# A two-layer recurrent-memory kernel: another order of the second layer's calls on all engines, step-size sums from half the products, last roots on fewer columns

## The chip, the cores and the metric

The kernel runs on one core of one Trainium2 chip. The metric is the device time of the program in microseconds (us). TensorE (PE) does matmuls and transposes, VectorE (DVE), ScalarE (ACT) and GpSimd (POOL) do elementwise work, SyncE (SP) issues the transfers. Each engine works through its own list of instructions in order, and semaphores order the engines among each other.

## The reference, cut to what matters

Sixteen sequences of 256 tokens with 128 channels go through two layers, each `x + attn(norm(x)) * silu(ffn(norm(x)))`. Layer 0 is softmax attention with a mixture of experts; it is not touched. Layer 1 is a test-time memory: for each sequence and head a small two-matrix net (8 to 32 to 8) gets one gradient step and is then read with the queries.

```
keys   = rmsnorm(split(x_n @ W_K)); values = split(x_n @ W_V); q = rmsnorm(split(x_n @ W_Q))
alpha, theta, eta = sigmoid(...)                 # theta * MAX_LR weighs the error of each token
grads  = clip(memory_grad(keys, values, theta))  # two layers, gelu, root mean square norm
new_W  = (1 - mean_t(alpha)) * W + mean_t(eta) * 0 - grads
out    = memory_forward(q, new_W);  g = silu(moe(xn));  x = x + out * g
```

The means over tokens of alpha and eta are the step sizes that the change speaks of.

## The kernel before, in words

All sixteen sequences of layer 0 run first (up to about 455 us), and the head of layer 1 overlaps with their end. In layer 1 every engine has a function `turn2(i)` that lists its calls for one turn by hand, and it runs once per turn. In one turn each engine works on several neighbouring sequences at different stages; the letters o, n, g, k, f name them. Below, m is the sequence whose gradient DVE computes in the turn. The order of the work is this list alone: an engine whose next call waits does nothing else.

What one turn does, by functions (the lines are those of the profile):

- DVE: `gate_hidden` (L2066, four per turn, multiplies the router's gates into the expert activations `actT`), `keep_blocks` (L2025, `gm`), `gate_queries` (L2111), `second_sums` (L2092), `read_sums` (L2033 to L2036), `roots` (L1945 and eleven small instructions of one Newton iteration, reciprocal roots of 129 columns at a time), `keys_queries` (L1957), `read_projections` (L1893), `new_weights` (L2044 to L2059), `gates` (L1911 to L1922), `gradient` (L1988 to L2006, ends in `dh`), `bells` (L1968), `first_sums` (L1976 multiplies `h1` and `kmv`, both in SBUF, then L1978 reduces), `sum_squares` (L1930), `gate_output` (L2073), `pick2` (L385 to L1903), `hidden_gradient` (L2016), `add_queries` (L2101, L2103), `finite` (L2081, L2085).
- POOL: `slopes` (L670, two halves after `bells`), `weigh_projections` (L646, `prow`), `targets` (L663, `kmv`), `repeat_gates` (L655, `thx`), `update2` (L676).
- ACT: three loads of function tables per turn (L1474, L1513, L1490), the gelus of 1024 columns `keys_gelu`, `tokens_gelu`, `queries_gelu` (L1490, L1497, L1592), `projection_squares` (L1460), `kqT_copy` (L1483), `first_copy` and `first_squares` (L1528, L1536, L1537), `gradient_copy` (L1563), `up_gelu` (L1546), `normalise2` (L1433).
- PE: `project` (L1011), nine `down` calls (L1198), five `up` calls (L1049), `turn_kq` (L1078), `hidden_keys` and `hidden_queries` (L1017), `first_output` (L1087), `turn_gradient` (L985), `turn_first` (L1095), `back` (L1125), `gradient_1` (L1153), `gradient_0` (L1163), `total` (L1174, L1177), `before_gelu` (L1138), `spread_gates` (L1064).

The path from one sequence's keys to `first_sums` goes through all engines: DVE `keys_queries`, PE `turn_kq`, ACT `kqT_copy`, PE `hidden_keys`, ACT `keys_gelu`, PE `first_output`, ACT `first_copy`, PE `turn_first`, ACT `first_squares`, DVE `first_sums`. The path of the gradient is DVE `gradient`, PE `turn_gradient`, ACT `gradient_copy`, PE `back`, DVE `hidden_gradient`, PE `gradient_0`, DVE `keep_blocks`, ACT `gradient_squares`, PE `total`, DVE `read_sums`, `roots`, `new_weights`.

SP stores the outputs and resets two small tiles by DMA in the background; its list is not touched. The first turns of layer 1 are written out ahead of the loops, as a head; four turns on DVE also carry a piece of `layer_stats` for the last four sequences.

## Time and profile before

| | us |
|---|---|
| median of 3 runs (876.54 to 878.4) | 878.08 |
| the profiled execution itself | 876.63 |
| its span in the trace | 874.5 |
| PE, DVE, ACT, POOL busy in it | 772.6, 657.2, 553.2, 362.9 |

The page gives busy time, the span in 40 slices, the chain of work that ended last and the costliest groups. The traces can also be read as a timeline (start, duration, engine, line, operation, tiles, count, and in brackets the idle time before it with what ended it). In layer 1 the turns repeat, so that one turn from the start of one `keep_blocks` to the next is the unit to read.

### The profile page before, as it was taken

What the parts mean: (1) busy time and instruction counts of PE and PEld (TensorE: products, weight loads), DVE (VectorE), ACT (ScalarE), POOL (GpSimd) and SP (SyncE); (2) the same over time, 40 slices, a digit from 0 to 9 for tenths busy, and PEclk for the clock granted to TensorE, in tenths of its full rate; (3) what the DMA queues carried; (4) which work ended last, traced back from release to release, by engine and by line L of the source; (5) the groups of instructions that cost most, each with busy time, mean ns of one, the idle gap of its engine ahead of it and who ended that gap; (6) DMA issues with size and microseconds to landing.
All of it is one profiled execution on the core that took longest, in us unless ns stands there. A gap on an engine that the chain in (4) does not pass through costs nothing.

```text
span 874.5 us, 17822 instructions
## 1 busy us (share of the span) xinstructions
PE 772.6 (88%) x6064; PEld 563.7 (64%) x6064; DVE 657.2 (75%) x1807; ACT 553.2 (63%) x915; POOL 362.9 (41%) x332
## 2 busy tenths in 40 slices
PE   0779999999999999999886999898999999999873
PEld 0666777777777777777654666566666666666652
DVE  7655667677677677776757778878888888888775
ACT  1234555555555555555468777788888888877751
POOL 4445766676667666676421222222212222222220
PEclk9658999999999999999989999999999999999976
DMA  7212212222122212221111000000000000000000
GB/s 244 98 73 74 98 57 92 98 98 90 60 97 99 79 69 98 99 97 50 50 55 46 0 11 23 7 16 22 22 22 22 22 22 22 23 10 19 22 7 18
DMA packets 19335, 48.79 MB, mean 56 GB/s; under 512 B 1712, under 2 KB 14512, under 8 KB 14896
## 3 DMA queue, kind: packets, MB, share of 16 engines
q1 hardware_dynamic: 18960, 47.39, 15.3%
q8 instruction: 50, 0.82, 0.4%
q10 hardware_dynamic: 288, 0.28, 0.2%
q14 instruction: 37, 0.30, 0.1%
HBM read 40.06 MB, written 2.36 MB: 49 GB/s over the span
## 4 chain that ended last, share of the span: by engine, by line
PE 47%; DVE 32%; issue 10%; ACT 5%; POOL 4%; DVEq 1%; DMA 0%; POOLq 0%; ACTq 0%
PE psum L835 7%; DVE mneg L1785 5%; PE psum L793 5%; PE psum L1049 4%; PE psum L880 4%; POOL xm L602 3%; DVE actT L2066 3%; PE psum L876 3%; PE psum L804 3%; PE psum L877 2%; PE psum L878 2%; DVE hh L1976 2%; PE psum L821 1%; PE psum L762 1%; PE psum L775 1%
## 5 line engine op out<-in xcount | busy, mean ns | idle before, releaser
L606 POOL TENSOR_TENSOR xm<-xhl,masks 128x512 fp32r<-128x512 f32 x128 | 160.3, 1280 | 89.3 <-PE psum L878 85.3
L1785 DVE TENSOR_REDUCE mneg<-psum 128x4 fp32r<-128x1024 f32 x128 | 156.7, 1224 | 48.1 <-PE psum L793 46.8
L1361 ACT ACTIVATE pT<-psum 128x1024 f32<-128x1024 f32 x128 | 130.8, 1022 | 96.0 <-PE psum L804 94.1
L602 POOL TENSOR_TENSOR xm<-masks,yT 128x512 f32<-128x512 f32 x64 | 80.5, 1278 | 67.8 <-PE psum L880 62.0
L670 POOL TENSOR_TENSOR slope<-slope,bell 128x512 f32<-128x512 f32 x32 | 39.9, 1267 | 107.8 <-DVE bell L1968 107.8
L793 PE MATMUL psum<-kst,qst 32*128 32x256 f32 x512 | 67.4, 338 | 15.0 <-DVE mneg L1785 10.2
L1049 PE MATMUL psum<-xnTs,wF 128*128 128x256 f32 x288 | 75.4, 392 | 0.5 <-ACT aTq L1592 0.2
L793 PEld LDWEIGHTS psum<-kst,qst 32*128 32x128 f32 x512 | 42.5, 194 | 50.1 <-issue 37.6
L1198 PE MATMUL psum<-actT,wF 128*128 128x256 f32 x288 | 74.2, 390 | 0.0
L804 PE MATMUL psum<-qst,kst 32*128 32x256 f32 x512 | 66.4, 333 | 2.8 <-ACT pT L1361 2.8
L835 PE MATMUL psum<-pT,v 128*32 128x256 f32 x1024 | 65.6, 384 | 0.2
L880 PE MATMUL psum<-xm,wT 128*128 128x256 f32 x256 | 65.8, 390 | 0.0
L676 POOL TENSOR_TENSOR x_all<-x_all,y 128x256 f32<-128x256 f32 x16 | 11.6, 727 | 115.1 <-DVE y L2111 115.1
L1049 PEld LDWEIGHTS psum<-xnTs,wF 128*128 128x128 f32 x288 | 51.0, 194 | 11.5 <-ACT actT L1546 5.2
L1198 PEld LDWEIGHTS psum<-actT,wF 128*128 128x128 f32 x288 | 52.1, 193 | 9.8 <-issue 5.1
L880 PEld LDWEIGHTS psum<-xm,wT 128*128 128x128 f32 x256 | 46.0, 193 | 6.8 <-issue 0.4
L1546 ACT ACTIVATE actT<-psum 128x512 f32<-128x512 f32 (+1 forms) x80 | 43.4, 548 | 8.7 <-PE psum L1049 8.0
L1775 DVE SCALAR_TENSOR_TENSOR kst<-psum,cst,khi 128x1024 fp32r<-128x1024 f32 x16 | 20.6, 1285 | 37.5 <-ACT khi L1351 37.5
L804 PEld LDWEIGHTS psum<-qst,kst 32*128 32x128 f32 x512 | 42.1, 190 | 6.6 <-issue 5.0
L2066 DVE TENSOR_TENSOR actT<-psum,actT 128x512 f32<-128x512 f32 x64 | 41.4, 682 | 1.3 <-PE psum L1064 1.1
L663 POOL TENSOR_TENSOR kmv<-kq,pro 128x256 f32<-128x256 f32 x16 | 11.7, 730 | 72.6 <-DVE kq L1957 68.2
L876 PE MATMUL psum<-xm,we_hi 128*128 128x256 f32 x128 | 41.8, 326 | 0.0
(240 smaller groups left out, 1965.6 us busy)
## 6 DMA issues: line engine op xcount, KB each, us to landing
masks<-mask_rows SPq DMA_DIRECT2D x32, 1024.0 KB, 4.7
nwf<-vec SPq DMA_DIRECT2D x16, 192.0 KB, 2.2
x_all<-in_L_attn_x SPq DMA_DIRECT2D x4, 512.0 KB, 7.5
hz<-zeros SPq DMA_DIRECT2D x16, 128.0 KB, 2.0
out<-x_all SPq DMA_DIRECT2D x16, 128.0 KB, 1.8
wF<-weights SPq DMA_DIRECT2D x1, 1152.0 KB, 6.5
wT<-weights SPq DMA_DIRECT2D x1, 1088.0 KB, 8.6
cst<-consts SPq DMA_DIRECT2D x1, 834.5 KB, 6.6
```

Source lines behind the costliest of these rows:

```text
L602: pool.tensor_tensor(xm1[:, c % 2, :, :], masks[:, l, q, 2 * c:2 * c + 2, :], yT[:, n % 2, :].unsqueeze(1).to_broadcast([P, 2, S]), ALU.mu ...
L606: ins = pool.tensor_tensor(xm0[:, c % 2, e2, :, :], xhl[:, n % NXB, :, :].bitcast(F32), masks[:, l, q, 2 * c + e2, :].unsqueeze(1).to_broa ...
L793: ins = nc.tensor.matmul(scr[:, 0, g2, t * S:t * S + S], qst[r:r + 32, a % NQ, j, t * P:t * P + P], kst[r:r + 32, a % NQ, j, :], start=Tru ...
L804: ins = nc.tensor.matmul(scr[:, 1, g2, t * S:t * S + S], kst[r:r + 32, e % NQ, j, t * P:t * P + P], qst[r:r + 32, e % NQ, j, :], start=Tru ...
L835: last = nc.tensor.matmul(oT[32 * g:32 * g + 32, j, :], v1[:, e % NV, H * c + NG * j + g, :], pT[:, (NU * e + 2 * j + 1 - g // 2) % NPT, g ...
L876: nc.tensor.matmul(pb[:, 0:S], we_hi[:, 2 * c + e2, :], xm0[:, c % 2, e2, 0, :], start=False, stop=False)
L880: last = nc.tensor.matmul(pb[:, 0:S], wT[:, T_EXP + E0 + 2 * c + e2, :], xm1[:, c % 2, e2, :], start=False, stop=end)
L1049: last = nc.tensor.matmul(ph[:, m % 2, c % 2 * S:c % 2 * S + S], wF[:, c, :], xnTs[:, k % NXT, :], start=True, stop=True)
L1198: last = nc.tensor.matmul(pf[:, 0:S], wF[:, T_DOWN - T_UP + c, :], actT[:, g % 2, c, :], start=(c == 0), stop=(c == NC1 - 1))
L1361: nc.scalar.activation(pT[:, (NU * e + u) % NPT, :, :, :].rearrange("p g c n -> p g (c n)"), scr[:, 1, :, :], ACT.Exp).then_inc(probs_read ...
L1785: dve.tensor_reduce(o, scr[:, 0, :, :].rearrange("p g (t n) -> p g t n", t=TT), AX_X, ALU.max, negate=True).then_inc(max_taken.sem, 1)
L2066: dve.tensor_tensor(a, ph[:, c % 2, :], a, ALU.mult).then_inc(gated.sem, 1)
```

## The change

Every `turn2` gets a new order, with the letters shifted by one turn, and the loops start one turn later; the calls that the head of PE needs for that are written out, and five calls leave the head of ACT for the first turn. On each engine the stages of a turn lie as many turns apart as before, save that some calls cross the turn's boundary. `repeat_gates` adds the two token halves on POOL, so that `total` needs one product per step size and not two. `roots` takes only the columns that are still needed: 65 and then 33 and 32 in the last three turns.

```diff
@@ gpsimd
-                    pool.tensor_copy(thx[:, :, :, :], th1[:, g % NTH, :, 0:2 * H].unsqueeze(3).to_broadcast([P, TT, 2 * H, HD])
-                                     ).then_inc(thx_ready.sem, 1)
+                    pool.tensor_tensor(thx[:, :, :], th1[:, g % NTH, 0, 0:2 * H].unsqueeze(2).to_broadcast([P, 2 * H, HD]),
+                                       th1[:, g % NTH, 1, 0:2 * H].unsqueeze(2).to_broadcast([P, 2 * H, HD]),
+                                       ALU.add).then_inc(thx_ready.sem, 1)
...
                 def turn2(i):
-                    o, k, f = i - 1, i + 2, i + 3
-                    weigh_projections(f)
-                    update2(o)
-                    repeat_gates(k)
-                    targets(f)
-                    slopes(k, 1)
-                    slopes(k, 0)
+                    q, n, g = i - 3, i, i + 1
+                    update2(q)
+                    repeat_gates(n)
+                    weigh_projections(g)
+                    targets(g)
+                    slopes(n, 1)
+                    slopes(n, 0)
@@ tensor
-                        for t in range(TT):
-                            nc.tensor.matmul(pg[:, GS + m:GS + m + 1], thx[:, t, m * H:m * H + H, :].rearrange("p h d -> p (h d)"),
-                                             cst[:, col:col + 1], start=(t == 0), stop=(t == TT - 1))
+                        nc.tensor.matmul(pg[:, GS + m:GS + m + 1], thx[:, m * H:m * H + H, :].rearrange("p h d -> p (h d)"),
+                                         cst[:, col:col + 1], start=True, stop=True)
...
+                    p, o, n, g, f = i - 2, i - 1, i, i + 1, i + 3
+                    down(o, 3)
...
+                    down(o, 6)
+                    turn_kq(g)
+                    down(o, 7)
+                    down(o, 8)
+                    hidden_keys(g)
+                    turn_new(o)
+                    first_output(g)
+                    hidden_queries(o)
+                    gradient_1(n)
+                    turn_gradient(n)
+                    turn_first(g)
+                    up(g, 0)
+                    up(g, 1)
+                    back(n)
+                    second_output(o)
+                    turn_gates(g)
+                    up(g, 2)
+                    turn_second(o)
+                    up(g, 3)
+                    up(g, 4)
+                    gradient_0(n)
+                    turn_gate(p)
+                    spread_gates(g, 0)
+                    turn_tokens2(f)
+                    spread_gates(g, 1)
+                    total(n)
+                    spread_gates(g, 2)
+                    spread_gates(g, 3)
+                    before_gelu(g)
+                    project(f)
+                    down(n, 0)
+                    down(n, 1)
+                    down(n, 2)
...
+                spread_gates(0, 0)
+                turn_tokens2(2)
+                spread_gates(0, 1)
+                spread_gates(0, 2)
+                spread_gates(0, 3)
+                before_gelu(0)
+                project(2)
+                for i in TURNS1[7:]:
@@ scalar
+                    p, o, n, g, k, f = i - 2, i - 1, i, i + 1, i + 2, i + 3
+                    first_copy(n)
+                    new_copy(p)
+                    queries_gelu(p)
+                    projection_squares(g)
+                    first_squares(n)
+                    gate_tanh2(p)
+                    gradient_copy(o)
+                    gate_inputs(g)
+                    up_gelu(n, 0)
+                    up_gelu(n, 1)
+                    second_copy(p)
+                    up_gelu(n, 2)
+                    second_output_copy(p)
+                    gates_copy(n)
+                    up_gelu(n, 3)
+                    up_gelu(n, 4)
+                    normalise2(f)
+                    second_squares(p)
+                    gradient_squares(o)
+                    tokens_copy2(k)
+                    router_exp(g)
+                    kept_weights(o)
+                    squared(n)
+                    bell_exp(n)
+                    scale_projections(k)
+                    error_function(n)
+                    kqT_copy(g)
+                    keys_gelu(g)
+                    tokens_gelu(n)
...
-                projection_squares(1)
...
-                first_copy(0)
-                gate_inputs(1)
                 normalise2(2)
-                up_gelu(0, 0)
-                first_squares(0)
-                up_gelu(0, 1)
-                normalise2(3)
-                up_gelu(0, 2)
@@ vector
-                    dve.scalar_tensor_tensor(out=xr[:, :], in0=ms[:, 0:NMS], scalar=1.0 / HD, in1=cst[:, C_EPS:C_EPS + NMS],
+                    c0 = R_KQ if here(k) else R_Z
+                    c1 = NMS if here(k - 1) else R_H if here(k - 2) else R_T
+                    dve.scalar_tensor_tensor(out=xr[:, c0:c1], in0=ms[:, c0:c1], scalar=1.0 / HD, in1=cst[:, C_EPS + c0:C_EPS + c1],
                                              op0=ALU.mult, op1=ALU.add).then_inc(rt.sem, rt.one())
...
-                    p, o, n, g, k, f = i - 2, i - 1, i, i + 1, i + 2, i + 3
-                    gate_hidden(g, 1)
-                    keep_blocks(n)
-                    gate_queries(p)
-                    second_sums(o)
-                    gate_hidden(g, 2)
-                    gate_hidden(g, 3)
-                    read_sums(n)
-                    roots(k)
...
-                    new_weights(n)
-                    gates(k)
-                    gradient(g)
-                    bells(g)
-                    first_sums(k)
...
-                    gate_hidden(k, 0)
+                    q, p, o, n, g, k = i - 3, i - 2, i - 1, i, i + 1, i + 2
+                    keep_blocks(o)
+                    gate_queries(q)
+                    second_sums(p)
+                    gate_hidden(n, 0)
+                    gate_hidden(n, 1)
+                    read_sums(o)
+                    gate_hidden(n, 2)
+                    gate_hidden(n, 3)
+                    roots(g)
+                    keys_queries(g)
+                    read_projections(k)
+                    new_weights(o)
+                    gradient(n)
+                    gates(g)
+                    bells(n)
+                    first_sums(g)
+                    gate_output(o)
+                    sum_squares(k)
+                    pick2(k)
+                    hidden_gradient(n)
+                    add_queries(p)
+                    finite(o)
```

In the head of DVE, `gate_hidden(0, 0)` moves behind the last statistics into the first turn.

## Rows read from the trace of the kernel before

**Rows 1.** Busy time by stretch: PE, PEld, DVE, ACT, POOL, then clock, DMA, GB/s.

```profile
640.00:736.00 96.00, 88.62 (x595) 61.08 (x592) 83.05 (x254) 80.11 (x145) 23.16 (x24) 1.00 0.06 22
```

**Rows 2.** Waits of DVE from 520 to 840 us: total, times, longest.

```profile
DVE hh L1976 <- ACT hh L1537: 20.1, 13, 2.0
```

**Rows 3.** Timeline: two successive starts of `keep_blocks` on DVE.

```profile
640.75 0.55 DVE L2025 TENSOR_TENSOR gm<-psum,cst 128x384 f32<-128x384 f32 x1
664.62 0.55 DVE L2025 TENSOR_TENSOR gm<-psum,cst 128x384 f32<-128x384 f32 x1
```

**Rows 4.** Timeline of DVE inside that turn.

```profile
641.87 1.28 DVE L2066 TENSOR_TENSOR actT<-psum,actT 128x512 f32<-128x512 f32 x2
643.49 0.30 DVE L1945 SCALAR_TENSOR_TENSOR xr<-ms,cst 128x129 f32<-128x129 f32 x1
650.80 0.17 DVE L1911 TENSOR_REDUCE rsm<-rex 128x2 f32<-128x32 f32 x1
653.58 0.43 DVE L2006 SCALAR_TENSOR_TENSOR dh<-du,cr 128x256 f32<-128x256 f32 x1
653.92 1.21 DVE L1968 TENSOR_TENSOR bell<-bell,psum 128x1024 f32<-128x1024 f32 x1
656.58 1.41 DVE L1976 TENSOR_TENSOR hh<-h,kmv 128x256 f32<-128x256 f32 x1 [1.45 <-ACT hh L1537]
```

**Rows 5.** Timeline of POOL in the same turn.

```profile
641.70 0.73 POOL L676 TENSOR_TENSOR x_all<-x_all,y 128x256 f32<-128x256 f32 x1 [6.64 <-DVE y L2111]
655.21 2.49 POOL L670 TENSOR_TENSOR slope<-slope,bell 128x512 f32<-128x512 f32 x2 [6.51 <-DVE bell L1968]
657.67 1.27 POOL L646 TENSOR_TENSOR prow<-pro,vec 128x512 f32<-128x512 f32 x1
```

**Rows 6.** Timeline: POOL and DVE at one early start of `roots`, and its last full one.

```profile
493.80 0.61 POOL L655 COPY thx<-th 128x512 f32<-128x512 f32 x1 [8.31 <-PE psum L1177]
494.07 0.49 DVE L1945 SCALAR_TENSOR_TENSOR xr<-ms,cst 128x129 f32<-128x129 f32 x1
833.96 0.29 DVE L1945 SCALAR_TENSOR_TENSOR xr<-ms,cst 128x129 f32<-128x129 f32 x1
```

**Rows 7.** Timeline of ACT: the steady turn, and one row of the head.

```profile
648.06 0.64 ACT L1460 ACTIVATE sq<-pro 128x512 f32<-128x512 f32 x1
648.76 0.60 ACT L1483 ACTIVATE kqT<-psum 128x512 f32<-128x512 f32 x1
649.38 1.28 ACT L1490 ACT_TABLE_LOAD   x1
650.67 1.02 ACT L1490 ACTIVATE aTk<-psum 128x1024 f32<-128x1024 f32 x1
655.89 0.38 ACT L1536 ACTIVATE h<-psum 128x256 f32<-128x256 f32 x1
...
462.20 0.87 ACT L1433 ACTIVATE xn<-x_all,shift,nrm 128x128 f32<-128x128 f32 x2
```

**Rows 8.** Timeline of PE in the steady turn.

```profile
644.36 1.77 PE L1011 MATMUL psum<-w_pro,xnTs 128*128 128x448 f32 x4
645.97 2.32 PE L1198 MATMUL psum<-actT,wF 128*128 128x256 f32 x10
651.84 1.13 PE L1017 MATMUL psum<-kqT,nwf 64*128 64x256 f32 x8 [0.55 <-ACT aTk L1490]
655.42 1.89 PE L1049 MATMUL psum<-xnTs,wF 128*128 128x256 f32 x8
661.99 1.09 PE L1163 MATMUL psum<-dh,kq 128*64 128x256 f32 x8
```

**Rows 9.** Timeline of DVE: a last Newton chain's ends, and one 32-column instruction.

```profile
852.98 0.30 DVE L1945 SCALAR_TENSOR_TENSOR xr<-ms,cst 128x129 f32<-128x129 f32 x1
856.53 0.22 DVE L2044 SCALAR_TENSOR_TENSOR cf<-rinv,xr,cst 128x1 f32<-128x1 f32 x1 [0.16 <-DVEq L1948]
...
651.76 0.18 DVE L1988 TENSOR_TENSOR wh<-ms,rinv 128x32 f32<-128x32 f32 x1
```

More of the change, by code:

```diff
@@ L420, in build @@
         kmv = sb("kmv", [P, 2, TT, D])
-        thx = sb("thx", [P, TT, 2 * H, HD])
+        thx = sb("thx", [P, 2 * H, HD])
         sel1 = sb("sel1", [P, NC1 - 1, P], F32R)
@@ L707, in _ @@
                 pool.memset(zeros[:, :, :], 0.0).then_inc(zeros_set, 1)
-                for i in TURNS1[5:]:
+                for i in TURNS1[7:]:
                     turn2(i)
@@ L1202, in turn2 @@
                 def turn2(i):
-                    o, n, g, k, f, h = i - 1, i, i + 1, i + 2, i + 3, i + 4
-                    gradient_1(g)
-                    spread_gates(k, 0)
-                    spread_gates(k, 1)
-                    turn_second(n)
-                    gradient_0(g)
-                    turn_gate(o)
-                    before_gelu(k)
-                    spread_gates(k, 2)
-                    spread_gates(k, 3)
-                    total(g)
-                    down(g, 0)
@@ L1215, in turn2 @@
-                    turn_tokens2(h)
-                    down(g, 1)
-                    down(g, 2)
-                    project(h)
-                    down(g, 3)
-                    down(g, 4)
-                    down(g, 5)
-                    down(g, 6)
-                    down(g, 7)
-                    turn_kq(f)
-                    down(g, 8)
-                    hidden_keys(f)
-                    turn_new(g)
-                    hidden_queries(g)
-                    first_output(f)
@@ L1230, in turn2 @@
-                    turn_gradient(k)
-                    up(f, 0)
-                    turn_first(f)
-                    up(f, 1)
-                    up(f, 2)
-                    turn_gates(f)
-                    up(f, 3)
-                    up(f, 4)
-                    back(k)
-                    second_output(g)
+                    p, o, n, g, f = i - 2, i - 1, i, i + 1, i + 3
+                    down(o, 3)
+                    down(o, 4)
+                    down(o, 5)
+                    down(o, 6)
@@ L1292, in _ @@
                 up(0, 4)
-                for i in TURNS1[5:]:
+                spread_gates(0, 0)
[5 more added lines that the diff above has]
+                project(2)
+                for i in TURNS1[7:]:
                     turn2(i)
@@ L1622, in turn2 @@
                 def turn2(i):
-                    o, n, g, k, f, j = i - 1, i, i + 1, i + 2, i + 3, i + 5
-                    gates_copy(g)
-                    up_gelu(g, 3)
-                    up_gelu(g, 4)
-                    router_exp(k)
-                    second_copy(o)
-                    second_output_copy(o)
-                    second_squares(o)
-                    gradient_squares(n)
-                    squared(g)
-                    bell_exp(g)
-                    tokens_copy2(f)
-                    error_function(g)
-                    scale_projections(f)
-                    kept_weights(n)
-                    projection_squares(f)
-                    kqT_copy(k)
-                    keys_gelu(k)
-                    tokens_gelu(g)
-                    new_copy(n)
-                    queries_gelu(n)
-                    first_copy(k)
-                    gate_tanh2(n)
-                    gradient_copy(g)
-                    gate_inputs(f)
-                    up_gelu(k, 0)
-                    first_squares(k)
-                    up_gelu(k, 1)
-                    normalise2(j)
-                    up_gelu(k, 2)
+                    p, o, n, g, k, f = i - 2, i - 1, i, i + 1, i + 2, i + 3
[28 more added lines that the diff above has]
+                    tokens_gelu(n)
                 z = B - 1
@@ L1679, in _ @@
                 attention_copy(z)
-                first_copy(0)
-                gate_inputs(1)
                 normalise2(2)
-                up_gelu(0, 0)
-                first_squares(0)
-                up_gelu(0, 1)
-                normalise2(3)
-                up_gelu(0, 2)
-                for i in TURNS1[6:]:
+                for i in TURNS1[7:]:
                     turn2(i)
@@ L2186, in _ @@
                 statistics(z - 2)
-                gate_hidden(0, 0)
                 statistics(z - 1)
                 statistics(z)
-                for i in TURNS1[6:]:
+                for i in TURNS1[7:]:
                     turn2(i)
```

10 lines of the change are left out of this document (1 added, 9 removed).

## The prediction

> **What bounds the kernel now.** I read the busy time by stretch first, then the waits of DVE, then one turn of the timeline engine by engine. In the steady part of layer 1 three engines are nearly full: of 96 us PE is busy 88.6, DVE 83.1, ACT 80.1, and the clock granted to PE is 1.00 [rows 1]. PE's share is of modelled ends, so it says less than it seems. One wait of DVE stands out: `first_sums` waits for ACT's `first_squares`, 20.1 us in 13 turns, 1.55 each [rows 2]. The turn lasts 664.62 - 640.75 = 23.87 us [rows 3].
>
> I call the start of `keep_blocks` zero. In the turn before, `roots` starts at 2.74, `gates` at 10.05, `bells` at 13.17, and `first_sums` at 15.83 after 1.45 of waiting [rows 4]. That instruction then takes 1.41, though `dh`, of the same 256 columns, takes 0.43. The reader is to see why: POOL begins its two `slopes` at 14.46, they end at 16.95, and the DVE product ends at 17.24, 0.29 later [rows 4, 5]. A DVE product of two SBUF tiles stands still while POOL reads SBUF. So the real price of this spot is not the wait of 1.45; `bells` start to product end is 4.07, and had ACT come 0.5 earlier it would still be 4.07, as slope two held the port until then. From the product's end to the next `keep_blocks` are 6.63, with two `gate_hidden` in it.
>
> The Trainium skill (SBUF — State Buffer, "Who interferes with whom") says that a VectorE instruction with two SBUF inputs contends with a GpSimd instruction that reads SBUF, and that the loser blocks for the whole instruction. The trace agrees that they contend, by the 1.41 above.
>
> **Gap between two POOL instructions.** The product ends at 657.99, while `weigh_projections`, queued behind the slopes without a pause, is recorded from 657.67 on and lasts 1.27, as a slope does [rows 4, 5]. So a waiting DVE product gets in between two POOL instructions that follow each other. The port must come free 0.43 before 657.99, at 657.56, some 0.15 before the slopes' recorded end of 657.70.
>
> **The change, part by part.**
>
> DVE. The same calls run, so the intrinsic time stays. Two `gate_hidden` (0.60 each, two end to start in 1.20 [rows 4]) move from before `keep_blocks` to behind it: `roots` starts at 2.74 + 1.20 = 3.94, the last gates are done at 4.02. `gradient` now precedes `gates`: it starts at 10.05 + 1.20 = 11.25, `dh` starts at 13.07 (it began 2.78 after `gates` did, 0.96 of it `gates` themselves), ends at 13.50; then `gates`, and `bells` at 14.37 as before plus 1.20. After the product's end 6.63 - 1.20 = 5.43 are left. So the new turn is 14.37 + (bells to product end) + 5.43, which is 23.87 again if that middle stays 4.07. All of the gain or loss per turn lies in that middle.
>
> ACT and PE up to `first_squares`. `project` now waits for the last gate and starts at 4.07; its next instruction starts 1.61 later, 5.68. Seven `down` of 0.43 (five take 2.15, to the next start [rows 8]) lead to 8.69; `keys_queries` is done by 8.34, so it does not delay `turn_kq`, 0.60, ending at 9.29. ACT has by then done `squared` from 3.90 on, the exponential, two scalings, a table load and the error function (1.04 + 1.05 + 0.92 + 1.30 + 0.92, estimates from the same kinds in [rows 7], starts to starts), 9.13. Then `kqT_copy` 9.33, table 9.95, `keys_gelu` 11.24, `tokens_gelu` 12.16 (0.92 each, [rows 7]), `first_copy` 13.07, `new_copy` 13.33. `queries_gelu` waits for PE: `first_output` begins at 12.31, `hidden_queries` at 12.77 and ends at 13.90 [rows 8], so it runs 13.94 to 14.96. `projection_squares` from 14.86 (0.64 [rows 7]), `first_squares` from 15.46: two copies, done at 16.12. PE is not late for it: `gradient_1` starts at 13.83 after `hidden_queries`, with `dh` there since 13.55, then `turn_gradient` 14.42 and `turn_first` 14.69 to 15.07 (0.6, 0.3 and 0.4, estimates: their passes are 32 or 128 columns, against the 1.09 of `gradient_0` and 1.13 of `hidden_queries` [rows 8]).
>
> So the product is ready at 16.15, 0.6 after DVE wants it. `bells` start 14.37 puts POOL's first slope at 15.66 (1.29 later, [rows 4, 5]); its port comes free 1.12 later, at 16.78. Ready at 16.15, the product goes in between the slopes and ends at 16.78 + 0.43 = 17.21. The second slope runs later, and has cover: `hidden_gradient` comes 2.7 later. The middle is 2.85 instead of 4.07, the turn 14.37 + 2.85 + 5.43 = 22.65, a gain of 1.22. What would spoil it: ready after 16.78, a margin of 0.63.
>
> What is late next. From `gradient_copy`'s end at 16.78 PE runs `back` 16.83 (1.06), five `up` chunks' last three (0.22 a pass, 10 passes, 2.2 [rows 8]) and three small calls (about 1.0, an estimate), 21.07; `gradient_0` needs `dh1` at 21.14, so it runs 21.2 to 22.3 [rows 8], in time for `keep_blocks` at 22.65. ACT ends its last gelu at 21.75, `normalise2` at 22.6, and waits for DVE. So PE is the next bound at 0.1 to 0.4 us. I allow 0.1 a turn for that.
>
> POOL. `repeat_gates` becomes a two-input sum of 256 columns, 0.73 (like `update2`), not 0.61 [rows 5, 6]. `weigh_projections` is moved past `update2` and behind `repeat_gates`, which waits for `total`'s result (1.65). So the sum runs 1.8 to 2.5, `weigh_projections` 2.5 to 3.8, and `roots` at 3.94 begins after it; `keys_queries` at 7.65 has long had it. If that cover goes, `roots`' first instruction stalls, as it did once: 0.49 instead of 0.29 beside the copy [rows 6]. Bounds 0 to 1.1 a turn, taken 0, as `total` begins 0.1 to 0.2 after `keep_blocks` ends. By the same section of the Trainium skill (SBUF — State Buffer) this is what speaks against the change: eight of the twelve instructions of `roots` read two SBUF tiles, and any that meets `weigh_projections` blocks to its end. The half products in `total` save PE some 0.4 a turn; ACT's sum of squares (at 1.25) bounds that call, so I take 0.
>
> Head. ACT's `normalise2(2)`, 0.87 [rows 7], now stands ahead of `first_copy(0)`, and the first `up_gelu` follow later; PE's order there is the same. This moves the first `keep_blocks` on by up to 1.5; `back` ahead of the last three `up` gives up to 1 back. Taken +1.0, bounds -1 to +2.
>
> Tail. The last two Newton chains lie on the path of the last sequence. 129 columns take 856.53 - 852.98 = 3.55 for eleven steps; a 32-column instruction takes 0.18 instead of 0.30 [rows 9], so 33 and 32 columns save 1.1 each, the few tensor-scalar steps less than the rest. The 65-column chain before them waits for ACT on either side; taken 0, bounds 0 to 1.5. With the shorter `total`, -2.5.
>
> **Sum.** `roots` from 494.07 to 833.96 [rows 6] are 14 turns (two Newton starts a turn apart, and 339.9 / 14 = 24.3, as four turns carry `layer_stats`). 14 x (-1.22 + 0.10) = -15.7; head +1.0; tail -2.5: -17.2. Against the profiled execution, 876.63, that is 859.4; the median of the runs, 878.08, lies 1.45 above it, so the forecast is 861.
>
> **Rivals.**
>
> The gap is missed. `first_squares` is done after 16.78, or the queued slope gets the port first: the product then ends at 18.43, the middle is 4.07 again and the turn 23.87. Time: 876.63 + 1.0 - 2.5 + 1.45 = 876.6, no difference. For it: the margin is 0.63 in a chain of twelve steps, three of which ACT now has ahead of `first_squares`. Against: the product did get in ahead of a queued POOL instruction [rows 4, 5]. The Trainium skill (SBUF — State Buffer, "Who interferes with whom") has it that issue order decides who blocks. Slope two is queued at 15.66, the product at 16.15, so that sentence, read strictly, gives this rival's time; the trace speaks against the strict reading by the 657.99 above.
>
> Another chain takes most of the gain. PE's 0.1 us of slack fails or `weigh_projections` meets `roots` (0.6 a turn): turn 23.25, 14 x 0.5 = 7 more, 869.
>
> Slower. `first_squares` is done after the second slope has ended, at 18.0 or later: from there each 0.1 costs 0.1 a turn, since DVE has nothing else to run. It needs ACT to be 1.85 later than I have it, for instance with PE at half clock in `hidden_queries` and `gradient_1`. At 18.7: 14 x 0.7 = 10, 886. Rows 1 show full clock, and PE gets no pause over 1 us in my walk, which is against it.
>
> **Chances.** Forecast 0.62, gap missed 0.14, most of the gain lost 0.14, slower 0.10. For the forecast alone the range is 855 to 867 (turns from 22.5 to 22.95, and the bounds of head and tail). With the others I give 853 to 876: it leaves out the slower rival and half of the missed gap. Faster by over 0.2% (what this measurement can tell): 0.62 + 0.14 + 0.04 = 0.80; within it 0.10; slower 0.10.
>
> **What would show it.** Right: `first_sums`' product ends about 0.3 after the first slope's recorded end, its wait falls to some 0.6, successive `keep_blocks` lie 22.6 to 22.9 apart. The POOL row of `weigh_projections` ends before `xr` starts, and `xr` keeps 0.30. Wrong: the product ends after the second slope; or DVE waits for PE at `keep_blocks` or `hidden_gradient`; or the last Newton chains keep 0.3 per instruction.

## The result, and the profile after

| | before | after |
|---|---|---|
| median of 4 runs, us | 877.34 (876.54 to 878.4) | 856.53 (854.96 to 858.5) |
| profiled execution, us | 876.63 | 855.19 |
| its span, us | 874.5 | 853.0 |
| ratio | | 0.9776 [0.9757, 0.9794] |

The change makes the kernel 2.2% faster. 861 had been predicted, 856.5 came. The first question is where the 21.4 us between the two profiled executions lie. I cut both spans at four starts of `roots` (`xr`): the third of the program, the eighth (the last turn with a piece of `layer_stats` is then over) and the seventeenth (the last full one).

| stretch | before | after | gain | predicted |
|---|---|---|---|---|
| up to the third `roots` | 494.07 | 495.30 | -1.2 | -1.0 |
| the next five turns | 125.55 | 117.09 | 8.5 | 5.6 |
| nine plain turns | 214.34 | 204.05 | 10.3 | 10.1 |
| from there to the end | 40.51 | 36.59 | 3.9 | 2.5 |

(The prediction spread 15.7 evenly over the fourteen turns.) The five turns are not alike before and after: before, all four pieces of `layer_stats` lie in them; after, the first piece comes one turn earlier, ahead of the third `roots`, and three are left. The first row of that piece in DVE's timeline before:

```profile
514.71 0.16 DVE L264 TENSOR_TENSOR nt<-stats 128x8 f32<-128x8 f32 x1
```

The same row after:

```profile
490.58 0.17 DVE L264 TENSOR_TENSOR nt<-stats 128x8 f32<-128x8 f32 x1
```

Two starts of `roots` after, from DVE's timeline, which answer to [rows 6]:

```profile
495.30 0.39 DVE L1947 SCALAR_TENSOR_TENSOR xr<-ms,cst 128x129 f32<-128x129 f32 x1
...
816.44 0.22 DVE L1947 SCALAR_TENSOR_TENSOR xr<-ms,cst 128x65 f32<-128x65 f32 x1
```

One plain turn on DVE in the changed kernel, from the timeline, answers to [rows 3, 4] (`keep_blocks` is now L2027, `bells` L1970, `first_sums` L1978):

```profile
631.23 0.56 DVE L2027 TENSOR_TENSOR gm<-psum,cst 128x384 f32<-128x384 f32 x1
...
644.18 0.43 DVE L2008 SCALAR_TENSOR_TENSOR dh<-du,cr 128x256 f32<-128x256 f32 x1
...
645.49 1.22 DVE L1970 TENSOR_TENSOR bell<-bell,psum 128x1024 f32<-128x1024 f32 x1
647.55 0.80 DVE L1978 TENSOR_TENSOR hh<-h,kmv 128x256 f32<-128x256 f32 x1 [0.83 <-ACT hh L1544]
...
653.91 0.56 DVE L2027 TENSOR_TENSOR gm<-psum,cst 128x384 f32<-128x384 f32 x1
...
657.75 0.29 DVE L1947 SCALAR_TENSOR_TENSOR xr<-ms,cst 128x129 f32<-128x129 f32 x1
```

The turn is 653.91 - 631.23 = 22.68; 22.65 was predicted. The product ends at 647.55 + 0.80 = 648.35, so that the middle (start of `bells` to the product's end) is 2.86; 2.85 was predicted and 4.07 it had been. POOL beside it, answering to [rows 5]:

```profile
646.79 2.68 POOL L671 TENSOR_TENSOR slope<-slope,bell 128x512 f32<-128x512 f32 x2 [6.52 <-DVE bell L1970]
654.88 0.73 POOL L677 TENSOR_TENSOR x_all<-x_all,y 128x256 f32<-128x256 f32 x1 [5.40 <-DVE y L2113]
655.71 0.63 POOL L655 TENSOR_TENSOR thx<-th 128x256 f32<-128x256 f32 x1
656.29 1.09 POOL L646 TENSOR_TENSOR prow<-pro,vec 128x512 f32<-128x512 f32 x1
```

The product was free to start at 647.55, when the first slope ran, and ended in the middle of the pair of slopes. The pair now takes 2.68 instead of 2.49: the product went in between, and the second slope paid about 0.2. `weigh_projections` is over at 657.38, before `xr` begins at 657.75, and `xr` keeps 0.29.

The wait of `first_sums` in the view of waits, 520 to 840 us, answers to [rows 2] (total, times, longest):

```profile
DVE hh L1978 <- ACT hh L1544: 12.0, 13, 1.7
```

The busy time of the steady stretch answers to [rows 1]:

```profile
640.00:736.00 96.00, 90.21 (x606) 61.95 (x604) 85.14 (x271) 84.14 (x151) 23.56 (x25) 1.00 0.06 20
```

The wait fell from 1.55 to 0.92 a turn. That is only half of the 1.2 us gained in a turn; the other half is the product's own time, 1.41 to 0.80. The tail in DVE's timeline, answering to [rows 9]:

```profile
834.45 0.20 DVE L1947 SCALAR_TENSOR_TENSOR xr<-ms,cst 128x33 f32<-128x33 f32 x1
...
837.06 0.22 DVE L2046 SCALAR_TENSOR_TENSOR cf<-rinv,xr,cst 128x1 f32<-128x1 f32 x1 [0.16 <-DVEq L1950]
```

33 columns take 2.61 from `xr` to `cf`, 129 took 3.55.

### The profile page after: what moved, and what is told of

The parts are those of the page before. It is cut to its first block, busy times and chain, and to the rows that moved or that the text cites. A ratio compares the mean times of both kernels' runs of the same rounds, so it can differ in the third digit from the quotient of the medians.

```text
span 853.0 us, 17694 instructions
## 1 busy us (share of the span) xinstructions
PE 760.4 (89%) x6000; PEld 553.6 (65%) x6000; DVE 647.9 (76%) x1807; ACT 551.4 (65%) x915; POOL 363.4 (43%) x332
## 3 DMA queue, kind: packets, MB, share of 16 engines
q1 hardware_dynamic: 18960, 47.39, 15.7%
HBM read 40.06 MB, written 2.36 MB: 50 GB/s over the span
## 4 chain that ended last, share of the span: by engine, by line
PE 58%; DVE 16%; ACT 14%; issue 7%; POOL 4%; DMA 0%; DVEq 0%; ACTq 0%; POOLq 0%
PE psum L836 7%; PE psum L1050 6%; PE psum L794 5%; DVE mneg L1784 5%; PE psum L881 4%; POOL xm L602 3%; PE psum L877 3%; PE psum L1018 2%; PE psum L805 2%; DVE actT L2068 2%; PE psum L1139 2%; ACT L1520 2%; ACT aTk L1497 2%; ACT L1497 2%; PE psum L1126 2%
## 5 line engine op out<-in xcount | busy, mean ns | idle before, releaser
L671 POOL TENSOR_TENSOR slope<-slope,bell 128x512 f32<-128x512 f32 x32 | 42.4, 1347 | 111.3 <-DVE bell L1970 111.3
L1050 PE MATMUL psum<-xnTs,wF 128*128 128x256 f32 x288 | 72.2, 387 | 0.5 <-ACT actT L1553 0.5
L1198 PE MATMUL psum<-actT,wF 128*128 128x256 f32 x288 | 68.2, 384 | 0.0
L1198 PEld LDWEIGHTS psum<-actT,wF 128*128 128x128 f32 x288 | 54.0, 192 | 11.9 <-issue 5.8
L1553 ACT ACTIVATE actT<-psum 128x512 f32<-128x512 f32 (+1 forms) x80 | 41.6, 567 | 14.3 <-PE psum L1050 14.2
L836 PEld LDWEIGHTS psum<-pT,v 128*32 128x32 f32 x1024 | 28.1, 109 | 20.8 <-ACT pT L1368 1.8
```

Source lines behind the costliest of these rows:

```text
L671: pool.tensor_tensor(slope[:, k % 2, h, :, :], slope[:, k % 2, h, :, :], bell[:, h, :, :], ALU.add).then_inc(slope_ready.sem, 1)
L836: last = nc.tensor.matmul(oT[32 * g:32 * g + 32, j, :], v1[:, e % NV, H * c + NG * j + g, :], pT[:, (NU * e + 2 * j + 1 - g // 2) % NPT, g ...
L1050: last = nc.tensor.matmul(ph[:, m % 2, c % 2 * S:c % 2 * S + S], wF[:, c, :], xnTs[:, k % NXT, :], start=True, stop=True)
L1198: last = nc.tensor.matmul(pf[:, 0:S], wF[:, T_DOWN - T_UP + c, :], actT[:, g % 2, c, :], start=(c == 0), stop=(c == NC1 - 1))
```

## The experiments

Twelve kernels ran. Times are medians; the ratios are to runs of the kernel before on the same chip and in the same session (876.65, 875.95 or 877.03). "The port" is the prediction's name for what makes a DVE product of two SBUF tiles stand still while POOL reads SBUF.

**1. The small parts alone.** The kernel before with the half products (the hunk of `thx` and that of the products, as in the change) and the narrow roots; the order stays.

```diff
-                    dve.scalar_tensor_tensor(out=xr[:, :], in0=ms[:, 0:NMS], scalar=1.0 / HD, in1=cst[:, C_EPS:C_EPS + NMS],
+                    c0 = R_KQ if here(k) else R_Z
+                    c1 = NMS if here(k - 1) else R_H if here(k - 2) else R_T
+                    dve.scalar_tensor_tensor(out=xr[:, c0:c1], in0=ms[:, c0:c1], scalar=1.0 / HD, in1=cst[:, C_EPS + c0:C_EPS + c1],
...
```

> The kernel before in its old order, with only the step-size sums from half the products and the last roots on fewer columns. Port theory (the gain per turn comes from where the product of first_sums meets the two slopes): no gain per turn, the turn stays 23.87 us; only the last two Newton chains shrink, 1.1 us each, and the last total a little: 877.3 - 2.5 = 874.8 us. Rival (PE sets the turn, and two products less per turn free it): 0.45 us a turn in 14 turns more, 868.5 us.

Measured 874.66, ratio 0.9985 [0.9961, 1.001]. The median is 2 us lower, and the interval reaches from 3.4 us faster to 0.9 slower. In its trace the plain turns are 23.87 long, as before: nothing is gained per turn. The gain is in the order.

**2. The port taken away from the old order.** `first_sums` reads its first operand from PSUM.

```diff
-                    dve.tensor_tensor(hh[:, 1, :, :], h1[:, k % 2, :, :], kmv[:, k % 2, :, :], ALU.mult).then_inc(h_sums.sem, 1)
+                    dve.tensor_tensor(hh[:, 1, :, :], pq[:, S:2 * S].rearrange("p (t d) -> p t d", t=TT), kmv[:, k % 2, :, :], ALU.mult
+                                      ).then_inc(h_sums.sem, 1)
...
```

PE waits for this product as well, at two places, before it writes that PSUM bank again.

> The kernel before in its old order; first_sums reads its first factor from PSUM and not from the copy in SBUF, so that it has one SBUF input; it still waits for the same two ACT instructions, and PE waits for it before it writes that bank again. Port theory: the wait for ACT stays 1.45 us, the product takes 0.43 us instead of 1.41 beside the slopes, the turn falls to 22.9 us, 14 x 0.98 = 13.7 less: 863.6 us. Rival (the wait for ACT is the price, the port none): 877 us. Third (PE or ACT stop the turn before): between 866 and 874 us.

Measured 875.49, ratio 1.0003 [0.9983, 1.0023]: a miss. Timeline of DVE in this kernel:

```profile
641.18 0.55 DVE L2030 TENSOR_TENSOR gm<-psum,cst 128x384 f32<-128x384 f32 x1
...
657.01 0.42 DVE L1980 TENSOR_TENSOR hh<-psum,kmv 128x256 f32<-128x256 f32 x1 [1.45 <-ACT hh L1541]
...
660.62 1.22 DVE L2021 SCALAR_TENSOR_TENSOR dh<-slope,psum 128x1024 f32<-128x1024 f32 x1 [0.41 <-PE psum L1129]
...
662.96 0.29 DVE L2086 TENSOR_SCALAR h2ok<-h 128x256 int32<-128x256 f32 x1 [0.32 <-ACT h L1610]
...
664.97 0.55 DVE L2030 TENSOR_TENSOR gm<-psum,cst 128x384 f32<-128x384 f32 x1
```

The stall is gone (0.42 instead of 1.41), and the turn is still 23.79. Two waits stand behind it that the kernel before does not have: `hidden_gradient` for PE's `back`, and `finite` for ACT's copy of the second output. I had cleared one of two limits of nearly the same length. New theory: the old order is bound twice, by the late product and by PE, which runs `back` and `second_output` behind all five `up`.

**3. The product moved early in the old order.** Two swaps, on PE and on ACT:

```diff
+                    turn_first(f)
                     up(f, 0)
-                    turn_first(f)
...
+                    first_squares(k)
                     up_gelu(k, 0)
-                    first_squares(k)
```

> The kernel before in its old order but for two swaps: PE turns the first output before the first up product, and ACT copies and squares it before the first up gelu. The product is then ready about 0.85 us earlier, inside the first slope. Port theory: it gets in between the two slopes, ends 1.2 us earlier in each turn, the turn falls to 22.65 us, if PE and ACT follow: 877.3 - 17 = 860 us. Rival (the whole new order is needed, since PE and ACT bound the old one): the turn falls by at most 0.3 us, 873 us or more.

Measured 875.57, ratio 0.9993 [0.9977, 1.001]: a miss. DVE in its timeline:

```profile
652.99 1.21 DVE L1968 TENSOR_TENSOR bell<-bell,psum 128x1024 f32<-128x1024 f32 x1
654.74 1.10 DVE L1976 TENSOR_TENSOR hh<-h,kmv 128x256 f32<-128x256 f32 x1 [0.54 <-ACT hh L1537]
...
659.35 1.22 DVE L2016 SCALAR_TENSOR_TENSOR dh<-slope,psum 128x1024 f32<-128x1024 f32 x1 [0.54 <-PE psum L1125]
...
661.68 0.29 DVE L2081 TENSOR_SCALAR h2ok<-h 128x256 int32<-128x256 f32 x1 [0.32 <-ACT h L1606]
```

POOL beside it:

```profile
654.28 2.68 POOL L670 TENSOR_TENSOR slope<-slope,bell 128x512 f32<-128x512 f32 x2 [6.51 <-DVE bell L1968]
```

Here the product does just what it does in the changed kernel: it gets in between the slopes (2.68 again) and the middle is 655.84 - 652.99 = 2.85. And the turn is unchanged. The 1.22 comes back in full: 0.54 + 0.32 in the two waits, 0.19 in the copy `find`, which now takes 0.36 instead of 0.17, and some 0.08 at each of the two waits, as the instruction that waited no longer starts before the recorded end of the one ahead. So the middle alone is worth nothing in the old order.

**4. The other limit alone.** The kernel before with PE's `back`, `second_output` and `turn_second` early, and ACT's copies with them; the product stays late. The listing shows PE's part:

```diff
                     up(f, 1)
+                    back(k)
+                    second_output(g)
+                    turn_gates(f)
                     up(f, 2)
-                    turn_gates(f)
+                    turn_second(g)
                     up(f, 3)
                     up(f, 4)
-                    back(k)
-                    second_output(g)
```

> The kernel before in its old order, but PE runs back and second_output before the last three up products and turn_second between them, and ACT copies the second output between the up gelus, as the kernel after does. The product of first_sums is as late as before. Two-limits theory (the product beside the slopes and PE's place of back each hold the turn near 23.8 us, so that lifting one alone gives nothing): the turn stays 23.87 us, 877 us within 2. Rival (only PE's place of back held the turn): 22.7 us a turn, 861 us. Port theory alone as first stated also expects no change here, but it had expected a gain in the runs with only the product moved, and there was none.

Measured 873.72, ratio 0.9982 [0.9965, 0.9999]. DVE in its timeline:

```profile
637.68 0.55 DVE L2025 TENSOR_TENSOR gm<-psum,cst 128x384 f32<-128x384 f32 x1
...
653.49 1.41 DVE L1976 TENSOR_TENSOR hh<-h,kmv 128x256 f32<-128x256 f32 x1 [1.45 <-ACT hh L1537]
...
661.54 0.55 DVE L2025 TENSOR_TENSOR gm<-psum,cst 128x384 f32<-128x384 f32 x1
```

The turn is 23.86, with the wait and the 1.41 of [rows 4].

**5. Both at once, in the old order.** Experiments 3 and 4 together.

> The kernel before in its old order with both: the two swaps that make the product of first_sums ready early, and back, second_output, turn_second and their copies moved ahead. Two-limits theory: now the turn falls, to between 22.6 and 23.0 us, 14 x 1.05 = 14.7 less: 862 us. Rival (something else in the new order is needed, such as the place of keep_blocks or of gradient): 870 us or more.

Measured 866.69, ratio 0.9891 [0.9851, 0.9932]. DVE in its timeline:

```profile
633.38 0.55 DVE L2025 TENSOR_TENSOR gm<-psum,cst 128x384 f32<-128x384 f32 x1
...
648.79 1.09 DVE L1976 TENSOR_TENSOR hh<-h,kmv 128x256 f32<-128x256 f32 x1 [0.54 <-ACT hh L1537]
...
656.72 0.55 DVE L2025 TENSOR_TENSOR gm<-psum,cst 128x384 f32<-128x384 f32 x1
...
658.16 1.29 DVE L2066 TENSOR_TENSOR actT<-psum,actT 128x512 f32<-128x512 f32 x2 [0.25 <-PE psum L1064]
```

Each alone gives 0 to 0.2%, both together 1.1%. The plain turns say it more cleanly: 23.87 before, 23.87 and 23.86 with one move, and 656.72 - 633.38 = 23.34 with both. So the two limits stand side by side, and the later one sets the turn. (14 x 0.53 = 7.4 us of the 9.3 us between the medians; this kernel's profile also has no fall of the clock in the five turns, see experiment 12.) Of the 1.22 of the middle, 0.33 is lost at a new wait for `spread_gates` (0.25 of it recorded as waiting), 0.19 to `find`, 0.12 to `xr` (0.42 beside POOL's copy) and 0.05 to other small steps: 0.53 is left. In the changed kernel's turn, 22.68, `find` takes 0.17 and `xr` 0.29, and `spread_gates` is not waited for. That its order gives the other 0.66 by keeping these spots free is read from the traces; no run takes it apart.

**6. The gap taken away from the changed kernel.** The two slopes are one POOL instruction of 1024 columns.

```diff
-                    slopes(n, 1)
-                    slopes(n, 0)
+                    slopes(n)
...
```

> The kernel after, with POOL's two slopes as one instruction of 1024 columns, so that there is no gap between them. Port theory: the product waits for the end of that one, 1.2 us later in each turn, the turn is 23.9 us again, 856.5 + 17 = 873.6 us, and only the tail's gain and that of the turns with layer_stats remain. Rival (POOL only slows DVE down in passing, or the earlier ACT alone gave the gain): within 3 us of 856.5 us.

Measured 865.86, ratio 0.9889 [0.9856, 0.9922]. DVE in its timeline:

```profile
653.46 1.22 DVE L1969 TENSOR_TENSOR bell<-bell,psum 128x1024 f32<-128x1024 f32 x1
655.52 1.89 DVE L1977 TENSOR_TENSOR hh<-h,kmv 128x256 f32<-128x256 f32 x1 [0.83 <-ACT hh L1543]
```

POOL beside it:

```profile
654.76 2.36 POOL L671 TENSOR_TENSOR slope<-slope,bell 128x1024 f32<-128x1024 f32 x1 [6.52 <-DVE bell L1969]
```

The wait is the same 0.83, but the product now takes 1.89 and ends 0.29 behind the slope's recorded end. The middle is 3.95 and the turns are 23.6. Both forecasts of the time are missed: the mechanism is that of the port theory, but the product ends 1.1 later and not 1.2, and a turn is 0.94 longer. About half of the gain (0.9889 against 0.9776) hangs on the boundary between two POOL instructions, though POOL itself is faster without it (2.36 against 2.49).

**7. and 8. How late may the product be?** In the changed kernel `first_squares` goes one place back, then three (both edits in one listing):

```diff
-                    first_squares(n)
                     gate_tanh2(p)
+                    first_squares(n)     # one place
                     gradient_copy(o)
                     gate_inputs(g)
+                    first_squares(n)     # or three
```

> The changed kernel, with ScalarE's `first_squares` one place later, behind `gate_tanh2`. The product of `first_sums` then becomes ready about 0.27 to 0.34 us later, some 1.05 us after GpSimd has begun the first slope, which lasts 1.25. Theory of the gap between the two slopes: it still arrives before the first slope ends, so it ends at the same time; the turn stays 22.68 and the kernel 855 to 858 us. Rival, the delay counts as it is: 14 turns x 0.3 = 4 us, 860 to 861. Rival, the gap is narrower than the first slope and is missed already: 14 x 1.1 = 15 us, 870 to 873.

> The kernel after, with ACT's first_squares behind gate_tanh2, gradient_copy and gate_inputs, which makes the product of first_sums ready some 0.9 us later, after the gap between the slopes. Port theory: a step, not a slope: the product waits for the second slope's end and ends 1.2 us later, the turn is 23.9 us, 873 us. Rival (only the wait for ACT counts): the product ends 0.5 us later, 23.2 us a turn, 864 us. Third (back is earlier by 0.7 us, since gradient_copy is, and that is what bounds): no loss.

One place: 857.55, ratio 0.9804 [0.9775, 0.9833]. Three places: 874.62, ratio 0.9987 [0.9968, 1.0006]. The timeline of DVE, one place back:

```profile
647.55 0.51 DVE L1978 TENSOR_TENSOR hh<-h,kmv 128x256 f32<-128x256 f32 x1 [1.12 <-ACT hh L1544]
```

POOL in the same kernel:

```profile
646.51 2.69 POOL L671 TENSOR_TENSOR slope<-slope,bell 128x512 f32<-128x512 f32 x2 [6.51 <-DVE bell L1970]
```

DVE, three places back:

```profile
655.70 1.31 DVE L1978 TENSOR_TENSOR hh<-h,kmv 128x256 f32<-128x256 f32 x1 [1.55 <-ACT hh L1544]
```

POOL in that kernel:

```profile
654.23 2.50 POOL L671 TENSOR_TENSOR slope<-slope,bell 128x512 f32<-128x512 f32 x2 [6.52 <-DVE bell L1970]
```

Counted from the start of the slopes, the product could begin at 0.76 in the changed kernel and ended at 1.56. One place back it could begin at 1.04 and ended at 1.55: the delay of 0.28 cost nothing. Three places back it could begin at 1.47, the second slope had gone ahead (2.50, not 2.68), and it ended at 2.78, 0.28 after the pair. Earlier does not help either: in experiment 3 the product could begin at 0.46 and ended at 1.56. The kernel before is one more point: there it could begin at 1.37 and was too late [rows 4, 5]. So the price of a delay is a step, with its edge somewhere between 1.04 and 1.37; from 0.46 up to 1.04 neither a delay nor an earlier product changes the end.

**9. What is left of the port.** The changed kernel with the product read from PSUM, as in experiment 2.

> The kernel after; first_sums reads its first factor from PSUM, so that POOL's slopes do not hold it, and waits for the same ACT instructions. The product then takes 0.42 instead of 0.80 us, beside undelayed slopes. Port theory: the turn falls by up to 0.38 us, 14 x 0.38 = 5.3 less: 851 us, if PE's slack of 0.1 to 0.4 us a turn allows it; with PE or ACT as the bound, 855 us. Rival (no port, the 0.8 us have another cause): no change, product still 0.8 us.

Measured 855.81, ratio 0.9771 [0.9735, 0.9807], which the changed kernel's own ratio falls into. DVE in its timeline:

```profile
646.24 0.42 DVE L1982 TENSOR_TENSOR hh<-psum,kmv 128x256 f32<-128x256 f32 x1 [0.84 <-ACT hh L1548]
...
652.61 0.56 DVE L2032 TENSOR_TENSOR gm<-psum,cst 128x384 f32<-128x384 f32 x1 [0.40 <-PE psum L1168]
```

The 0.38 that the product saves comes back as a wait of `keep_blocks` for PE's `gradient_0`, 0.40. So the changed kernel's turn is bound at the same 22.68 on DVE's side and on PE's: the bound that the prediction saw "at 0.1 to 0.4 us" is there at about zero. In this trace PE works without a pause from `first_output`, which waits 0.82 for ACT's `keys_gelu`, up to `gradient_0`. So further work on the port would give nothing unless that stretch of PE, or ACT ahead of it, gets shorter too.

**10. The half products, in the changed kernel.** Whole products and POOL's copy again: the first and third hunks of the change's diff taken back.

> The changed kernel, with the step sizes from whole products again: GpSimd's copy of 128x512 and two sums of 128x1 for each of four totals on TensorE in place of one. The prediction took the halving at nothing: 855 to 858 us. Rival: TensorE now has little room in a turn (busy 90.2 of 96 us), and four more short products (0.95 us for eight in place of 0.50 for four) push `bell` on ScalarE back by what the 0.22 us wait behind them does not absorb, 0.2 us a turn: 859 to 860.

Measured 857.95, ratio 0.9803 [0.9776, 0.983]; successive `keep_blocks` lie 22.67 and 22.69 apart. The half products are worth nothing that these runs can tell, as the prediction had it.

**11. The narrow roots, in the changed kernel.** All turns on 129 columns: the edit shown in experiment 1 taken back.

> The changed kernel, with the roots of every turn on all 129 columns. Prediction's terms: two short chains of the tail longer by 1.1 us each and the 65-column one at nothing: +2.2, 858 to 859 us. By the trace of the changed kernel the 65-column chain gains as well (2.91 against 3.54 us from `xr` to `cf`): +2.2 to +3.4, 858.5 to 860. Rival, the tail's gain comes from the new order and the half products alone: 855 to 857.

Measured 860.39, ratio 0.983 [0.9802, 0.9858]; the two kernels above, in the same session, are at 857.55 and 857.95, so by the medians the narrow roots give 2.4 to 2.8 us. In this kernel's timeline the 65-column chain is wide again:

```profile
820.33 0.28 DVE L1944 SCALAR_TENSOR_TENSOR xr<-ms,cst 128x129 f32<-128x129 f32 x1
...
823.86 0.22 DVE L2043 SCALAR_TENSOR_TENSOR cf<-rinv,xr,cst 128x1 f32<-128x1 f32 x1 [0.16 <-DVEq L1947]
```

It takes 3.53, against 2.91 in the changed kernel (816.44 to 819.35).

**12. The pieces of `layer_stats` one turn later.** The change starts DVE's loop at a turn number higher by one and leaves the pieces at their numbers, so that they come one turn earlier counted from the loop's start; here they go back by one.

```diff
-                    if i in TURNS1[7:11]:
-                        layer_stats(dve, late, True, BE, B, (i,))
+                    if i in TURNS1[8:12]:
+                        layer_stats(dve, late, True, BE, B, (i - 1,))
...
```

> The changed kernel, with VectorE's four pieces of `layer_stats` one turn later each, as in the kernel before. Theory: the first piece falls into a wait of VectorE when it comes in an early turn, and this gave 0.7 to 2 us of the gain that the prediction did not have: 857 to 858.5 us. Rival, the gain came from elsewhere (the turns around the pieces are shorter for the same reason as all others): no change, 855 to 857.

Measured 852.26 (848.99 to 853.73), ratio 0.9735 [0.9706, 0.9764]: a miss in the other direction, and the fastest version of all. Its runs do not overlap with those of experiment 7 in the same session (855.09 to 858.94), which is the changed kernel in all but one place. So my theory does not explain the surplus in these turns. The view by stretch shows one turn a line, from one `roots` to the next: length, busy times (PE, PEld, DVE, ACT, POOL), granted clock, DMA share, GB/s. The second and the fourth of the five turns in the kernel before:

```profile
518.57:544.56 25.99, 24.09 (x152) 16.60 (x150) 20.80 (x67) 20.37 (x37) 6.01 (x7) 0.93 0.02 7
569.79:595.69 25.90, 23.83 (x149) 16.08 (x148) 20.98 (x67) 20.03 (x37) 5.78 (x6) 0.93 0.06 19
```

The third and the fourth in the changed kernel:

```profile
541.64:567.02 25.38, 23.24 (x149) 15.64 (x147) 21.02 (x68) 20.10 (x36) 5.63 (x6) 0.96 0.06 20
567.02:589.70 22.68, 21.45 (x145) 14.84 (x143) 20.12 (x65) 19.78 (x36) 5.82 (x6) 1.00 0.06 22
```

The same two turns, one place back (experiment 7):

```profile
538.12:563.63 25.51, 23.37 (x141) 15.72 (x141) 20.78 (x69) 20.10 (x36) 5.64 (x6) 0.90 0.06 20
563.63:589.46 25.83, 24.61 (x151) 16.40 (x147) 20.02 (x65) 20.10 (x36) 5.62 (x6) 0.90 0.05 18
```

The same two turns in experiment 12:

```profile
541.65:565.55 23.90, 21.80 (x145) 14.91 (x143) 21.13 (x71) 19.76 (x36) 5.82 (x6) 1.00 0.06 21
565.55:589.12 23.57, 21.82 (x145) 14.90 (x143) 20.64 (x68) 19.77 (x36) 5.81 (x6) 1.00 0.06 21
```

In the five turns the granted clock falls to its lower level (0.50, 1.2 of 2.4 GHz) for 2 to 7 us at a time, soon after a piece: near 518 and 569 in the kernel before, near 540 in the changed one, near 540 and 562 in experiment 7, and nowhere between 490 and 596 in experiments 9 and 12. Of the changed kernel's and the experiments' turns above, those with a fall are 25.4 to 25.8 long, those without 23.9 or less. Ahead of these falls stands a wait of PE's `total` for `keep_blocks`, which the piece has delayed (0.84 at 538.4 in the changed kernel, 0.92 at 560.3 in experiment 7; in the kernel before it is `spread_gates` that waits, 0.93 at 516.3 and 1.14 at 567.2), but a wait of 0.92 at 563.8 in the changed kernel and one of 0.83 at 562.3 in experiment 12 were followed by no fall.

So these profiles, one of each kernel, show that the length of these five turns (120.3 us in experiment 7, 117.1 in the changed kernel, 115.9 and 114.5 in experiments 12 and 9) goes with the clock. Experiments 10 and 11 had the same two falls as experiment 7, and 120.2 and 120.3 us. A fall does not cost time everywhere: in the changed kernel's turn from 793.76 on the mean clock is 0.94, and it lasts 22.68 like the others. That placing the pieces one turn later prevents the falls in every run is not shown. My theory's own term may still be there: without a fall, the five turns take 115.9 with four pieces (experiment 12) and 114.5 with three (experiment 9, which differs by its product too, though the plain turns of both are 22.67), 1.4 for a piece.

## Why the prediction was right

*The middle, 4.07 to 2.85: right, as a mechanism and as a number* (2.86). Experiment 6 takes the gap away and loses the step; 7 and 8 find its edge. The rival in which the queued slope goes first is refuted, and experiment 8 shows what the other half of that rival would have cost: late for the gap, the kernel takes 874.6 us, where the prediction put 876.6. The product was ready 0.17 later than forecast (its wait is 0.83, not "some 0.6"), which the margin of 0.63 covered. One reading of the old turn was wrong: "had ACT come 0.5 earlier it would still be 4.07". That product would have been free at 0.87 after the slopes' start, and experiment 7 gets in at 1.04. The strict reading of the Trainium skill (SBUF — State Buffer, "Who interferes with whom"), by which issue order decides who blocks, holds here only against an instruction that already runs: the product waits for the end of the slope in progress (1.89 in experiment 6), but goes ahead of a second slope that was queued before it (2.68 for the pair).

*"All of the gain or loss per turn lies in that middle": right as a sum, wrong as a cause.* As a sum it holds for the change as it stands, since nothing else in DVE's turn got longer. But experiments 2 and 3 had the short middle without any gain. The turn before had a second limit of nearly the same length, PE's late `back`, and it shows in no wait of the kernel before, as DVE came late to it. The prediction moved `back` ahead in its walk through PE ("`back` 16.83") and so used the second half of the change without pricing it. That the number came out is in this part luck: by the same reading, the two swaps of experiment 3 were forecast at 860 us ("if PE and ACT follow"), and gave nothing.

*Turn, 22.65 plus 0.10 for PE: 22.68.* Two small misses cancel in it: up to `bells` 14.26 for 14.37, from the product's end on 5.56 for 5.43. The bound by PE is there (experiment 9), but it costs nothing beyond 22.68. Nine plain turns: 10.1 predicted, 10.3 measured. The allowance of 1.4 us in all was not needed.

*Five turns with `layer_stats`: mis-sized, 5.6 against 8.5.* The prediction gave them the plain turns' gain. The 8.5 holds two things more. One is a fall of the clock: in the profile before two turns have one (mean clock 0.93 each), in the profile after a single fall lies across two turns (0.98 and 0.96). In the old order the five turns take 125.6 with two falls, 123.7 and 123.1 with one (experiments 1 and 4), and after, 117.1 with one and 114.5 without (experiment 9): 1.9 to 2.6 a fall, an estimate from single executions. The other is the piece that left these turns, some 1.4. That leaves 4.5 to 5.2 for the order, a little under the 5.6. This is the largest error of the sum, and the surplus is luck as far as the prediction goes. It also took "no pause over 1 us" as speaking against half clock, and the clock fell in experiment 7 in turns where PE's longest wait was 0.92.

*Head, -1.0 against -1.2: right as a number, but not tested.* The third `roots` starts at 494.1 on average in the six kernels with the old order, at 495.2 in the eight with the new; the latter alone spread from 491.8 to 496.6, and a piece of `layer_stats` now lies in this stretch.

*Tail, 2.5 against 3.9.* The narrow roots give 2.4 to 2.8 (experiment 11), of which the 65-column chain, taken at 0 with bounds 0 to 1.5, has 0.6; the 33-column chain saves 0.94 and not 1.1. The rest of the 3.9 goes with the clock, though no run isolates it: roughly, among the seven profiles with the new order and narrow roots the tail lasts 39.3 us at a mean clock of 0.69 (experiment 9) and 35.9 at 0.83 (experiment 12). Before it was 40.5 at 0.69, after 36.6 at 0.79. With full columns and a clock of 0.84 it lasts 38.1 (experiment 11), 2.2 more than in experiment 12 at a like clock.

*`weigh_projections` before `roots`, and the half products: 0 each, right* (657.38 against 657.75; experiment 10). Two slips of the text changed nothing: `roots` has eleven instructions, of which eight read two SBUF tiles, and not twelve; and the rival at 869 is 868 by its own terms.

## What to carry to other kernels

A wait that stands out at the bound may hide a second limit of the same length, which showed in no wait here; before pricing one edit alone, walk each other engine through the turn and see when it would be needed next. Where two engines share a port, a boundary between two instructions of the one can be a door for the other, so work cut in two pieces can be better than one shorter piece (here the product took 0.80 beside two slopes and 1.89 beside one). Steps with an edge (made or missed) are worth testing with a small and a large delay.

## What the runs showed of the hardware

- A DVE product of two SBUF tiles that waits gets in between two POOL instructions that are queued without a pause; POOL's next one is then about 0.2 longer (slopes 2.68 for 2.50; `weigh_projections` 1.27 behind a product, 1.09 otherwise).
- One POOL sum of 1024 columns took 2.36, two of 512 took 2.50; a POOL sum of 256 columns with two broadcast inputs took 0.63.
- In experiment 7 the granted clock fell to 0.50 for 2 to 7 us in two turns in which PE's longest wait was 0.92 us; they are 3.9 us longer than the same two in experiment 12, out of 4.5 for the five. A fall late in the changed kernel (mean clock 0.94 in its turn) cost its turn nothing.
- A DVE product that took 1.41 and 0.80 beside POOL's slopes took 0.42 in both orders once one factor came from PSUM.
